# Two masks of the third score part of images 1 to 3, made by GpSimd instead of VectorE

**Trace summary.** How to read it: one execution, slowest core, us unless ns; L and a number is a source line. 1 busy time by engine, 2 the same in 40 slices (tenths; PEclk the granted TensorE clock), 3 DMA queues, 4 the chain that set the end, 5 groups by cost and what they waited for, 6 DMA issues and landing times.

```text
span 247.9 us, 5721 instructions; the slowest of 8 cores (243.0 to 247.9 us)
## 1 busy us (share of the span) xinstructions
PE 211.5 (85%) x2187; PEld 157.2 (63%) x2187; DVE 193.7 (78%) x367; ACT 159.5 (64%) x287; POOL 102.1 (41%) x164
## 2 busy tenths in 40 slices
PE   5688798775999799999897999889997888999881
PEld 1424475364857678778565778668776766877651
DVE  1035597799278979999958899999788999977962
ACT  2237633687769568986662799856778796866500
POOL 0000052868808370598081266592763182340000
PEclk9559999799799799999999999999999999999998
DMA  5980168975999430120699431205995000004003
GB/s 93 264 271 0 42 146 229 228 156 136 264 215 211 80 42 3 45 86 4 207 226 212 123 39 45 88 4 178 218 214 158 3 0 1 3 0 89 3 0 85
DMA packets 24763, 27.33 MB, mean 110 GB/s; under 512 B 14048, under 2 KB 19552, under 8 KB 24736
## 3 DMA queue, kind: packets, MB, share of 16 engines
q1 hardware_dynamic: 24128, 26.51, 44.7%
q10 hardware_dynamic: 608, 0.46, 0.8%
HBM read 17.78 MB, written 9.18 MB: 109 GB/s over the span
## 4 chain that ended last, share of the span: by engine, by line
PE 39%; DVE 22%; ACT 10%; issue 9%; DMA 6%; SPq 2%; POOL 1%; DVEq 0%; POOLq 0%; ACTq 0%
PE t_ps L666 6%; PE s_ps L655 6%; DMA qk_op<-qk_rows 5%; DVE smax L1289 5%; PE o_ps L677 3%; PE a_ps L555 3%; PE a_ps L633 3%; DVE prob L1298 3%; PE a_ps L594 3%; ACT probT L901 2%; PE s_ps L658 2%; DVE att_r L1321 2%; DVE qk_blocks L1232 2%; PE a_ps L701 2%; PE a_ps L581 2%
## 5 line engine op out<-in xcount | busy, mean ns | idle before, releaser
L895 ACT ACTIVATE prob<-prob 128x512 f32<-128x512 f32 x64 | 40.4, 631 | 30.1 <-DVE prob L1298 29.7
L666 PE MATMUL t_ps<-c_ident,prob 128*128 128x128 f32 x256 | 40.3, 281 | 10.2 <-ACT probT L901 10.0
L1289 DVE TENSOR_REDUCE smax<-s_ps 128x8 f32<-128x512 f32 x64 | 43.4, 678 | 7.0 <-PE s_ps L658 6.8
L1298 DVE TENSOR_TENSOR prob<-s_ps,smax 128x512 f32<-128x512 f32 x64 | 44.2, 691 | 2.2
L655 PE MATMUL s_ps<-c_ident,c_middle 128*128 128x128 f32 x256 | 41.9, 287 | 3.0 <-DMA qk_op<-qk_rows 2.8
L901 ACT ACTIVATE probT<-t_ps 128x512 f32<-128x512 f32 x64 | 37.7, 590 | 10.0 <-PE t_ps L666 9.5
L655 PEld LDWEIGHTS s_ps<-c_ident,c_middle 128*128 128x128 f32 x256 | 28.7, 146 | 12.4 <-issue 6.8
L666 PEld LDWEIGHTS t_ps<-c_ident,prob 128*128 128x128 f32 x256 | 27.6, 144 | 13.4 <-issue 7.2
L677 PE MATMUL o_ps<-probT,v_op 128*32 128x128 f32 x512 | 27.2, 284 | 0.3 <-ACT probT L901 0.3
L658 PE MATMUL s_ps<-qk_op 96*128 96x128 bf16 x256 | 25.3, 221 | 0.0
L658 PEld LDWEIGHTS s_ps<-qk_op 96*128 96x128 bf16 x256 | 20.2, 99 | 0.8
(11 more groups left out here) (152 smaller groups left out, 412.0 us busy)
## 6 DMA issues: line engine op xcount, KB each, us to landing
qk_op<-qk_rows SPq DMA_DIRECT2D x24, 256.0 KB, 9.2
qk_rows<-qk_blocks SPq DMA_DIRECT2D x9, 512.0 KB, 3.1
qk_op<-qk_rows SPq DMA_DIRECT2D x6, 512.0 KB, 7.8
out<-out_sb SPq DMA_DIRECT2D x8, 256.0 KB, 7.4
xin<-x SPq DMA_DIRECT2D x6, 256.0 KB, 8.0
qk_op<-qk_rows SPq DMA_DIRECT2D x8, 192.0 KB, 6.2
qk_rows<-qk_blocks SPq DMA_DIRECT2D x3, 384.0 KB, 5.4
c_last<-in_last SPq DMA_DIRECT2D x1, 913.0 KB, 11.9
```

Source lines behind the costliest of these rows:

```text
L666: last = nc.tensor.transpose(t_ps[:, r * P:(r + 1) * P], prob[:, u % RING, r * P:(r + 1) * P], cs["ident"][:, :])
L895: a(prob[:, u % RING, :], prob[:, u % RING, :], ACT.Exp).then_inc(sm["prob_ready"], 1)
L1289: st.did(v_.tensor_reduce(smax[:, u % 2, :], seg, AX.X, ALU.max))
L1298: v_.tensor_tensor(prob[:, u % RING, :].rearrange("p (a j) -> p a j", j=TOK), seg, smax[:, b, :].unsqueeze(2).to_broadcast([P, 2 * R, TOK] ...
```

**Old kernel.**

- time, median of 3 runs (lowest to highest): 249.85 us (248.73 to 250.65)
- profiled execution, slowest core: span (no other time of it was recorded): 247.9 us
- spans of the 8 cores: 243.0 to 247.9 us
- TensorE matmuls, busy: 211.5 us (85%)
- VectorE, busy: 193.7 us (78%)
- ScalarE, busy: 159.5 us (64%)
- GpSimd, busy: 102.1 us (41%)
- TensorE, first matmuls of a score (L655): idle before them, of it until `qk_op<-qk_rows` landed: 3.0 us, 2.8 us
- chain that ended last: TensorE, VectorE, ScalarE, GpSimd: 39%, 22%, 10%, 1%
- masks on VectorE (L1232): 30 instructions, 13.9 us

**Reference program.**

```
x = x + conv3x3(sign(groupnorm(x)), sign(w))      # 32 images of 64 x 64 x 32
y = groupnorm(x)
# first 16 channels: attention in 8 x 8 windows, 4 heads
q, k, v = split(y[..., :16] @ w_qkv.T + b_qkv)
x1 = softmax(q @ k.T / 2 + pos_emb) @ v
# last 16 channels: 2-D Fourier transform, amplitude and phase scaled, transformed back
F = rfft2(y[..., 16:])
x2 = abs(irfft2((abs(F) * amp_w + amp_b) * exp(1j * (angle(F) * pha_w + pha_b))))
out = x + concat(x1, x2) @ proj_w.T + proj_b
```

**Modification.** VectorE no longer makes the two masks of the third part of images 1 to 3; GpSimd makes them with two multiplications of its own, which stand behind its subtraction (`other_parts`) and, in every turn, ahead of `phase`. They wait for the third part, for the masks of the second part (the count of `blocks_ready` is what SyncE's stores wait for, and it has to rise in order), and for the store of the image before. Image 0 is as before.

```diff
+            def blocks_of_third(i):
+
+                n, = pieces(i)
+                pool.wait_ge(sm["part3_ready"], n + 1)
+                pool.wait_ge(sm["blocks_ready"], 6 * n + 4)
+                pool.wait_ge(*blocks_out(n - 1, 2))
+                for b in range(2):
+                    times(qk_blocks[:, 2, :, b, :], qk_parts[:, 0, :].rearrange("p (u i) -> p u i", i=TOK), cs["blocks"][:, b:b + 1]).then_inc(sm["blocks_ready"], 1)
+
...
                 if cur == 0:
                     other_parts(nxt)
                     quotient(cur)
+                    blocks_of_third(nxt)
                     phase(cur)
                 elif cur is not None:
                     quotient(cur)
                     if nxt is not None:
                         other_parts(nxt)
+                        blocks_of_third(nxt)
                     phase(cur)
...
                 run(first, at(3, 3, 3), nxt, lambda: blocks(nxt + 1, 0))
                 run(side, at(3, 6, 6), nxt, lambda: blocks(nxt + 1, 1))
-                run(last, at(3, 6, 6), nxt, lambda: blocks(nxt + 1, 2))
```

**After the run.** The edit cost 3.2% of the run time.

The changed kernel took 257.60 us (median of 4 runs, 256.71 to 258.32), the kernel before 249.74 us beside it: a ratio of 1.0316, 95% interval 1.0281 to 1.0351. It is slower by 7.9 us; 4.2 us had been forecast. Times are medians of all runs; ratios and their intervals go by the runs in the faster of two states in which executions on all 8 cores occur, so they are not quotients of the medians.

The account below looks back on a forecast made before the run. Engines were taken as coupled step by step: TensorE needs ScalarE's exponentials, ScalarE works in order, GpSimd sets nothing. 3.7 + 1.8 = 5.5 us, less about 1.3, gives 4.2 on 249.85: 254.0 us, between 250.6 and 257.0.

Parts of the forecast that it names:

- 3.7 us of standing in the turn of image 1: Turn of image 1: sines started at 123.46, phase comes at about 127.1, so ScalarE and the exponentials behind wait 3.7 us.
- 4.6 in that of image 2: Turn of image 2: phase comes at about 178.3, sines had started at about 173.7, so ScalarE stands 4.6 us more.
- 2.8 us that were to vanish in TensorE's idle time ahead of image 3: Turn of image 2: some 2.8 us of the 4.6 can vanish before image 3's scores, which wait for a load.
- 1.3 us for lighter VectorE steps and work that runs on: Subtracted from the 5.5 us sum: about 1.3 us for VectorE's lighter steps and work running on while ScalarE stands.
- the phase would be late: GpSimd's phase, behind VectorE's second-part masks and its own two, comes at about 127.1 and 178.3 us; image 0 has room.
- The way to the other side: Buffers bridge both stands, image 3's load stays the limit, VectorE's 2.6 us count: 249.0 us; no chance of its own.
- The late store of the moved masks: Ahead of image 3: its load starts at most 1 us later, as its store waits for GpSimd; no chance given.

**Why the prediction had the direction and missed the size.**

The main cause of the 7.9 us is GpSimd's order. Its masks of the third part wait for VectorE's masks of the second, and the phase of the current image, from which ScalarE computes its sines, stands behind them in the same list and comes 11 to 13 us later. In the turns of images 1 and 2 (a turn handles one image and prepares the next) ScalarE then stands at its sines for 4.21 and 5.28 us, with ready softmax work behind them, and TensorE stands 2.10 and 3.63 us for sums that GpSimd forms behind the phase. This was tested by itself: with VectorE's masks and their stores as in the kernel before, and only the phase made late by the same wait and two masks of no use, the kernel took 258.21 us, a ratio of 1.030 (1.018 to 1.043). With the phase put ahead of the masks, and those of image 3 left to VectorE, it took 249.60 us, a ratio of 0.9975 (0.993 to 1.002).

The forecast was 3.7 us of standing in the turn of image 1 and 4.6 in that of image 2, less 2.8 us that were to vanish in TensorE's idle time ahead of image 3, less 1.3 us for lighter VectorE steps and work that runs on: 4.2 us. Point by point:

- That the phase would be late, that the sines would wait for it in the turns of images 1 and 2 and not in that of image 0: right. The phase was forecast to be there at 127.1 and 178.3 us (its terms add up to 178.2); it was there at 125.7 and 179.3, the second one in a turn that began 2.6 us late.
- The step that failed is the clock, which was no term of the sum at all. Behind the stand of 3.63 us TensorE was granted 0.51 for five microseconds where it had had 1.00, and the delay grew from 5.7 us at the sines to 7.5 us at the next inverse transform. From the sines of image 2 to those of image 3 the eight cores took 40.9 to 42.1 us, against 39.7 to 40.4 before. With 22 and 40 small matmuls filling the two stands the clock behind the second stayed at 1.00 on all eight cores, and six of them took 39.7 to 39.9 us. The time of that kernel, 256.60 us, can't be told from the changed kernel's, so the clock's share in the metric stays open.
- The 2.8 us were mis-sized as well: the profile's page gave them as the sum of two waits of the whole span, and the one ahead of image 3 was 1.35 us on that core and 0 on four of the others:

```profile
190.01 0.66 PE L655 MATMUL s_ps<-c_ident,c_middle 128*128 128x128 f32 x4 [1.35 <-DMA qk_op<-qk_rows]
```

- Nor did the end gain those 1.35 us: TensorE began the scores of image 3 6.1 us late instead of 7.5, but ScalarE, which comes to its exponentials there by its own list, was 7.5 us late, and the last output matmuls were 7.4. In the kernel before, the cores that stood 1.35 to 1.65 us there took 40.1 to 40.4 us from the sines of image 2 to those of image 3 and the others 39.7, so at most 0.7 us was to be had.
- The stands were priced too high in return. Counted from the start of the third part of the next image, the sines came 2.2 us later in the turn of image 1, of which about 1 us was caught up behind them, and 3.1 us later in that of image 2, for 3.7 and 4.6 forecast. ScalarE's stands themselves were longer, 4.21 and 5.28 us, but it reached the sines sooner: their table load began at 120.25 us in the turn of image 1, where it had begun at 122.17 before. So the waits alone cost some 4.2 us. The filled stands bear this out: five cores with the clock at 1.00 in both turns took 146.5 to 146.6 us from the start of the third part of image 2 to the end, two such cores of the kernel before 142.1 and 142.4. That the forecast comes near is luck, as its terms were wrong in both senses.
- The way to the other side, in which buffers let TensorE and VectorE run through the stands and 2.6 us less of VectorE's work count: VectorE itself stood 5.26 us in the turn of image 2 (1.56 at that place before), and where nothing waits for the moved masks they bring no gain, as the 249.60 us show.

The waits and the slower clock behind the second stand make 5 to 7 us on a core. The mean span of all cores rose by 7.0 us. About 1 us of the mean lies ahead of the turn of image 1, where the cores of each kernel are up to 4.6 us apart; its cause stays open.

The late store of the moved masks, as the rival cause, makes none of the loss of the changed kernel: no core of it stood for the load of image 3. It takes over once the phase is early. With the masks of all three images behind the phase the kernel took 253.47 us (a ratio of 1.007 to 1.022); the loads of image 3 were issued 1.6 us later, TensorE stood 0.84 to 4.21 us for them, and the four cores that stood 2.36 us or more got a clock of 0.54 to 0.86 behind it.

**What to carry to other kernels.**

Before work is moved to an engine with idle time, read what stands behind it in that engine's list, and when the wait that comes with it ends: here the masks were small, 2.2 to 2.6 us a pair, and the 8 us of waiting ahead of them delayed everything that came after. Don't credit a delay against an idle time elsewhere unless the row of that very wait, on the cores that set the time, shows it, and the other engines wait there too. When TensorE is made to stand for microseconds, price the slower matmuls behind the stand as well (here 1 to 2.4 us for a stand of 3.63). And compare cores that are alike: the slowest core of one kernel and that of another can differ in the clock they were granted.

**What the runs showed of the hardware.**

VectorE's two attention products of a pair took 2.03 us in the kernel before, while GpSimd was at its phase, and 0.76 us in the changed kernel, where GpSimd stood idle. The kernel before, timelines of VectorE and GpSimd:

```profile
113.72 2.03 DVE L1331 TENSOR_TENSOR att<-att_u,sums_of 128x256 f32<-128x256 f32 x2
```

```profile
113.26 1.33 POOL L1092 TENSOR_TENSOR arg<-arg,sq 128x544 f32<-128x544 f32 x1
114.55 0.92 POOL L1038 TENSOR_TENSOR z_diff<-zs 128x256 f32<-128x256 f32 x1
```

The changed kernel, timeline of VectorE:

```profile
113.05 0.76 DVE L1342 TENSOR_TENSOR att<-att_u,sums_of 128x256 f32<-128x256 f32 x2
```

So VectorE was faster beside an idle GpSimd, just ahead of the stands. That this is part of why ScalarE reached its sines 1.9 us earlier in the turn of image 1 is likely, but was not tested. (The Trainium skill, "SBUF — State Buffer", section "Who interferes with whom", says that a VectorE instruction with two SBUF inputs contends with a GpSimd instruction that reads SBUF; the rows agree, 2.03 us against 0.76.) The same mask of 128 x 1024 bf16 took 0.44 us on VectorE (0.87 us for two) and 1.12 us or more on GpSimd.
